# First attention stage: stacked operands taken through a DRAM scratch area, and one mask product per PSUM bank

### What is the reference?

```
qkv = layernorm(x) @ w_qkv + b_qkv          # 16 heads of 16 dims
scores = einsum('bhqd,bhkd->bhqk', q, k) * 16 ** (-0.5)
scores = where(mask, -inf, scores)          # heads 0-3: causal; heads 4-15: causal, 64 back
w = softmax(scores)
x = x + (w @ v) @ w_out + b_out
```

### Which lines change?

**Stacks.** The uses rk and rq go, with their products, their copies and the selection matrices. Instead SP stores `a_kh`, `a_kl`, `a_qh` and `a_ql` in four DRAM tensors `turned0` to `turned3` (`spill`, four transfers of 128 partitions by 512 for each half t of the heads), waits until they have landed, and reads them back into the right rows of `a_ks` and `a_qs` (`stack`, nine transfers for each half: three of 32x4x512 and six of 16x4x512). The zero rows of `a_qs` are set once at the start by DVE (L678 of the changed kernel; 96 partitions by 8192 elements), since no transfer ever writes them. The scale of 1/4, which lay in the selection, goes into the weights of q, which ACT scales once.

**Masks.** In an m use the products of the heads come first, and then one product of the identity with the mask, repeated over the heads by a zero stride, covers the bank. The columns that it streams are the same as before.

```diff
+                def spill(s, t):
+                    at_least(sp, stacked[t], STACK * s)
+                    at_least(sp, f_dve, ev(s, NF, at["k", t]))
+                    for i, part in enumerate((kh, kl, qh, ql)):
+                        sp.dma_start(turned[i][t * P:(t + 1) * P, :], part[:, t, :].bitcast(F32)).then_inc(spilled[t], 16)
+                def stack(s, t):
+                    at_least(sp, s_done, ev(s - 1, 2 * NU, 2 * t_last[2 * t + 1] + 1))
+                    at_least(sp, spilled[t], SPILL * (s + 1))
+                    for i, (k, q) in enumerate(((0, 2), (0, 3), (1, 2))):
+                        r = i * PAIR
+                        sp.dma_start(ks[r:r + PAIR, t * PT:(t + 1) * PT, :].bitcast(F32),
+                                     turned[k][t * P:(t + 1) * P, :].rearrange("(a c) n -> c a n", c=PAIR)
+                                     ).then_inc(stacked[t], 16)
+                        for j in range(2):
+                            sp.dma_start(qs[r + j * DH:r + (j + 1) * DH, t * HT + j:(t + 1) * HT:2, :].bitcast(F32),
+                                         turned[q][t * P:(t + 1) * P, :].rearrange("(a j d) n -> j d a n", j=2, d=DH)[j]
+                                         ).then_inc(stacked[t], 16)
...
                     if core:
+                        stack(s, 1)
                         m_rows(s, 1)
                     if tail:
                         at_least(sp, t_dve, summed)
                         sp.dma_start(rows, xres[:, 1 - par]).then_inc(x_stored, 16)
                         at_least(sp, x_stored, stored)
                     if front:
+                        if s < 0:
+                            sp.wait_ge(dve_ready, 2)
+                        spill(s + 1, 0)
+                        spill(s + 1, 1)
+                        stack(s + 1, 0)
                         m_rows(s + 1, 0)
                         clear(s + 1)
...
-                    elif kind == "rk":
-                        at_least(act, s_done, ev(s - 1, 2 * NU, 2 * t_last[k // 2] + 1))
-                        nc.scalar.copy(ks[0:ONES, k, :], src[0:ONES]).then_inc(f_act, 1)
...
+                            nc.scalar.activation(wraw[:, :, 0:H], wraw[:, :, 0:H], ACT.Copy, scale=DH ** -0.5).then_inc(w_scaled, 1)
+                            nc.scalar.activation(bq[:], bq[:], ACT.Copy, scale=DH ** -0.5).then_inc(w_scaled, 1)
...
-                nc.vector.memset(selz[:], 0.0).then_inc(dve_ready, 1)
-
+                nc.vector.memset(qs[0:ONES].bitcast(F32), 0.0).then_inc(dve_ready, 1)
...
-                    elif kind in ("rk", "rq"):
-                        c, t, a = kind[1], k // PT, k % PT
-                        hi, lo = (kh, kl) if c == "k" else (qh, ql)
-                        at_least(pe, f_dve, ev(s, NFD, dve_no[at[c, t]]))
-                        pe.matmul(dst[0:ONES, :], sel[c + "h"][:, a].rearrange("p b c -> p (b c)"), hi[:, t, :],
-                                  start=True, stop=False)
-                        ins = pe.matmul(dst[0:ONES, :], sel[c + "l"][:, a].rearrange("p b c -> p (b c)"), lo[:, t, :],
-                                        start=False, stop=True)
                     elif kind == "m":
                         heads, qb, k0, n = k
                         at_least(pe, q_masked, ev(s, HEADS, heads[-1]))
                         at_least(pe, k_half, ev(s, QT, heads[-1] // HT))
+                        nh = len(heads)
+                        o = dst[:, 0:nh * n].rearrange("p (h c) -> p h c", c=n)
+                        mask, c0 = (mask_g[:], n - P) if heads[0] < GLOBAL else (mask_l[:, BAND - n:BAND], 0)
                         for j, h in enumerate(heads):
-                            o = dst[:, j * n:(j + 1) * n]
-                            pe.matmul(o, qb16[:, h, qb * P:(qb + 1) * P], kb16[:, h // HT, k0:k0 + n],
-                                      start=True, stop=(h < GLOBAL))
-                            if h < GLOBAL:
-                                ins = pe.matmul(o[:, n - P:n], identb[:], mask_g[:], start=False, stop=True,
-                                                skip_group_check=True)
-                            else:
-                                ins = pe.matmul(o, identb[:], mask_l[:, BAND - n:BAND], start=False, stop=True)
+                            pe.matmul(o[:, j], qb16[:, h, qb * P:(qb + 1) * P], kb16[:, h // HT, k0:k0 + n],
+                                      start=(j == 0), stop=False, skip_group_check=True)
+                        ins = pe.matmul(o[:, :, c0:n], identb[:], mask.unsqueeze(1).to_broadcast([P, nh, n - c0]),
+                                        start=False, stop=True, skip_group_check=True)
...
                     if u == t_first[t]:
-                        by = [i for i in range(NF) if FRONT[i][0] in ("rk", "rq") and FRONT[i][1] // 2 == t]
-                        at_least(pe, f_act, ev(s, NFA, act_no[[i for i in by if by_act[i]][-1]]))
-                        if not all(by_act[i] for i in by):
-                            at_least(pe, f_dve, ev(s, NFD, dve_no[[i for i in by if not by_act[i]][-1]]))
+                        pe.wait_ge(stacked[t // 2], STACK * (s + 1))
```

More of the change, by code:

```diff
@@ L147, in rotation, with phase_a @@
     return bank, before
-def phase_a(nc, x_in, x_out, slots, w_qkv, b_qkv, w_out, b_out, nseq):
+def phase_a(nc, x_in, x_out, slots, turned, w_qkv, b_qkv, w_out, b_out, nseq):
     UNITS = units_of_scores()
@@ L168, in phase_a @@
              spread(9, 5.5, MAXG) + [(15, ("mT", 0))] + spread(13, 10.0, MAXL) + [(23, ("mT", 1))])
-    for p, slot in enumerate((15, 15, 16, 16, 18, 18, 21, 22)):
-        timed += [(slot, ("rk", p)), (slot, ("rq", p))]
-    BY_ACT = (1, 5, 7)
     timed.sort(key=lambda x: x[0])
@@ L177, in phase_a @@
     s_bank, s_before = rotation(2 * NU, 3)
[L178 to L181, removed]
     at = {use: i for i, use in enumerate(FRONT)}
@@ L206, in phase_a @@
         headmask = sb("headmask", [P, HT])
[L207 to L211, removed]
         wraw, oraw = sb("wraw", [P, KT, 3 * H]), sb("oraw", [P, KT, H])
@@ L259, in phase_a @@
         f_done = sem("f_done")
-        f_act = sem("f_act")
+        w_scaled = sem("w_scaled")
+        spilled, stacked = ([sem(n + "%d" % i) for i in range(QT)] for n in ("spilled", "stacked"))
         f_dve = sem("f_dve")
@@ L292, in phase_a @@
         W_DMAS = 16 * (4 + 2 * QT)
+        SPILL, STACK = 16 * 4, 16 * 9
         mt_at = [FRONT.index(("mT", g)) for g in range(2)]
@@ L436, in front_use @@
                     kind, k = FRONT[i]
-                    if kind in ("T", "q", "k", "rk", "rq") and not (kind == "rq" and not by_act[i]):
+                    if kind in ("T", "q", "k"):
                         at_least(act, f_done, ev(s, NF, i))
@@ L445, in front_use @@
                         dst, b = (qh, bq) if kind == "q" else (kh, bk)
-                        at_least(act, f_done, ev(s - 1, NF, NF - 1))
+                        at_least(act, spilled[k], SPILL * s)
+                        if kind == "k":
+                            at_least(act, k_half, ev(s - 1, QT, k))
                         nc.scalar.activation(dst[:, k, :], src, ACT.Identity, bias=b[:, k:k + 1]).then_inc(hi_done, 1)
-                    elif kind == "rk":
-                        at_least(act, s_done, ev(s - 1, 2 * NU, 2 * t_last[k // 2] + 1))
-                        nc.scalar.copy(ks[0:ONES, k, :], src[0:ONES]).then_inc(f_act, 1)
[L452 to L457, removed]
                 def mask_q(s, h):
@@ L601, in front_use @@
                     at_least(dve, f_done, ev(s, NF, i))
[L602 to L608, removed]
                     if kind == "v":
@@ L715, in front_use @@
                         if isinstance(s, int) and s == 0 and i == at["q", 0]:
[L716 to L717 removed]
+                            pe.wait_ge(dve_ready, 4)
+                        at_least(pe, f_dve, ev(s, NF, at["T", 1]))
                         w = slice(k * P, (k + 1) * P) if kind == "q" else slice(H + k * P, H + (k + 1) * P)
@@ L834, in body @@
                             fronts()
-                pe.wait_ge(w_ready, 14)
+                pe.wait_ge(w_ready, 12)
                 iterations(pe, body)
@@ L2884, in transformer_block @@
     made1 = [t[0:n * STEP * P, :] for t, n in zip(made[NG - 1:] + made[:NG - 1], STEPS1)]
-    phase_a(nc, x, x1, slots, w["w_qkv"], w["b_qkv"], w["w_out"], w["b_out"], nseq)
+    turned = [nc.dram_tensor("turned%d" % i, (H, SEQ), F32, kind="Internal").ap() for i in range(4)]
+    phase_a(nc, x, x1, slots, turned, w["w_qkv"], w["b_qkv"], w["w_out"], w["b_out"], nseq)
     with ExitStack() as ctx:
```

40 lines of the change are left out of this document (12 added, 28 removed).

### What does the profiler show before the change?

One profiled execution on the slowest core, in us unless ns is written; L12 is line 12 of the kernel. 1 busy time (PEld: TensorE's weight loads), 2 busy tenths in 40 slices (PEclk: granted clock), 3 DMA queues, 4 the chain that ended last, 5 costly groups with the idle time before them and its releaser, 6 DMA issues. The chain is left out here.

```text
span 2838.9 us, 52966 instructions
## 1 busy us (share of the span) xinstructions
PE 2468.8 (87%) x16640; PEld 1962.6 (69%) x16656; DVE 1939.0 (68%) x4957; ACT 1604.4 (57%) x3209; POOL 1373.2 (48%) x1593
## 2 busy tenths in 40 slices
PE   6988899889988688988999599999989579999983
PEld 3666666666666457877999477777767479888862
DVE  7677767776776387686556578888876645666754
ACT  4766666766766225555777345444434257666641
POOL 1333334333433244444754354577777345655566
PEclk9999999999999799998999799999999789999996
DMA  4112111211121336756998433454444378888884
GB/s 167 54 69 83 54 61 54 98 53 54 61 90 46 127 117 212 251 177 209 324 323 307 152 92 104 134 160 151 152 144 154 138 264 306 290 301 302 296 269 146
DMA packets 208230, 464.66 MB, mean 164 GB/s; under 512 B 26834, under 2 KB 118996, under 8 KB 206932
## 3 DMA queue, kind: packets, MB, share of 16 engines
q1 hardware_dynamic: 158804, 326.99, 33.7%
q0 software_dynamic: 49152, 134.28, 14.2%
HBM read 217.37 MB, written 243.27 MB: 162 GB/s over the span
## 5 line engine op out<-in xcount | busy, mean ns | idle before, releaser
L374 POOL TENSOR_SCALAR_AFFINE_SELECT a_pt<-a_pt 128x512 f32<-128x512 f32 (+1 forms) x320 | 173.9, 543 | 597.1 <-ACT a_pt L481 596.9
L1051 POOL DMA_INDIRECT slots<-f_xn,k_picks x256 | 262.6, 1026 | 241.5 <-PE f_Z L1559 90.8
L2640 POOL DMA_INDIRECT f_yg<-made,k_picks x256 | 254.9, 996 | 171.3 <-PE f_Z L2833 97.2
L622 DVE TENSOR_REDUCE a_mx<-a_FB 128x2 f32<-128x384 f32 (+4 forms) x512 | 274.5, 591 | 52.7 <-PE a_FB L747 37.0
L481 ACT ACTIVATE a_pt<-a_S 128x384 f32<-128x384 f32 (+3 forms) x640 | 254.7, 456 | 76.8 <-PE a_S L769 76.4
L1779 POOL DMA_INDIRECT k_yg<-made,k_picks x224 | 225.0, 1005 | 128.1 <-issue 61.1
L741 PE MATMUL a_FB<-a_kb,a_qb 128*128 128x192 bf16 (+4 forms) x1008 | 193.5, 255 | 69.1 <-issue 40.5
L1789 POOL DMA_INDIRECT slots<-b_staged,k_picks x192 | 194.9, 1015 | 78.3 <-issue 57.9
L741 PEld LDWEIGHTS a_FB<-a_kb,a_qb 128*128 128x128 bf16 x1024 | 98.9, 97 | 136.2 <-issue 68.2
L463 ACT ACTIVATE a_qb<-a_qh,a_headmask 128x512 bf16<-128x512 f32 x256 | 182.9, 731 | 0.0
L2765 DVE SCALAR_TENSOR_TENSOR f_cb<-f_yg,k_wall,f_cb 128x256 f32<-128x256 f32 x256 | 124.1, 485 | 85.9 <-DMA f_yg<-made,k_picks 78.8
(11 more groups left out here) (415 smaller groups left out, 6720.1 us busy)
## 6 DMA issues: line engine op xcount, KB each, us to landing
f_xg<-slots SPq DMA_DIRECT2D x164, 512.0 KB, 6.0
made<-f_ye SPq DMA_DIRECT2D x164, 512.0 KB, 4.1
slots<-a_zeros SPq DMA_DIRECT2D x16, 2560.0 KB, 9.2
a_xin<-in_x SPq DMA_DIRECT2D x16, 512.0 KB, 10.0
x_after_a<-a_xres SPq DMA_DIRECT2D x16, 512.0 KB, 2.9
f_wexp<-in_w_exp SPq DMA_DIRECT2D x8, 1024.0 KB, 11.7
normalised<-b_rxn SPq DMA_DIRECT2D x16, 512.0 KB, 3.6
f_xs<-normalised SPq DMA_DIRECT2D x16, 512.0 KB, 5.7
```

What stands on the lines that cost most here:

```text
L374: ins = nc.gpsimd.affine_select(out=v[:, :, 0:P], in_=v[:, :, 0:P], compare_op=ALU.is_ge, fill=0.0, base=0, pattern=[[0, nh], [1, P]], cha ...
L622: nc.vector.tensor_reduce(mx[:, heads[0]:heads[0] + nh, qb], src[:, 0:nh * n].rearrange("p (h c) -> p h c", c=n), AX.X, ALU.max).then_inc( ...
L1051: nc.gpsimd.indirect_dma_start(out=slots[GROUP1[s]][:, :], out_offset=bass.IndirectOffsetOnAxis(ap=picks[:, i:i + 1], axis=0), in_=xn[:, s ...
L2640: nc.gpsimd.indirect_dma_start(out=yg[:, b, k, :], out_offset=None, in_=made[s // BATCH][:, :], in_offset=bass.IndirectOffsetOnAxis(ap=pic ...
```

### How fast was the old version?

| | us |
|---|---|
| median of 3 runs | 2841.06 (2840.20 to 2847.95) |
| the profiled execution | 2840.67, span 2838.9 |
| PE busy over the span | 2468.8 (87%) |
| DVE busy | 1939.0 (68%) |
| ACT busy | 1604.4 (57%) |
| POOL busy | 1373.2 (48%) |
| the first stage's last store is issued at | 961.8 |

### What was expected?

PE was taken to set the pace in the first attention's loop, though not by streaming alone. A loop gain of 139 us less 4 at the start and 10 for one stop gave 125: 2841 to 2716 us, range 2690 to 2778.

### Did it help?

Faster: a run takes 5.3% less time than it did.

The changed kernel took 2694.8 us (median of 4 runs, 2692.6 to 2698.2) against 2844.5: the ratio is 0.947, with a 95% interval from 0.945 to 0.950. The forecast was 2716, in a range from 2690 to 2778.

The account below looks back on a forecast made before the run.

Parts of the forecast that it names:

- the stretch: First attention's loop, from the first rk use to a sequence's last turned maxima: 23.0 us, forecast 14.2.
- products: The 32 selection products of a turn on PE, 0.244 us each: their removal saves 7.8 us.
- gaps: Two PE stops a turn before m uses, waiting for ACT's bf16 queries behind copies: both go, 2 x 1.23 = 2.5 us.
- the new wait: PE's m uses waiting for DVE's reductions, now without rk and rq between: at most 2.4 us a turn, taken as 1.5.
- other idle time: PE's idle time in the stretch besides the gaps, 3.9 - 2.5 = 1.4 us, forecast to stay.
- the prediction's estimate of 11.7 us: Reads for slot 0 at the skill's rates: 3 x 262 KB at 189 GB/s, 6 x 131 KB at 104; still hidden.
- the first rival: Reads late by a few us each turn, PE stops at slot 0, for instance 4 us: 2776 us; chance 0.13.
- the slower one: SP's 17 transfers before slot 0 served one behind another, 2.0 us each: 2954 us; chance 0.05.
- the start: Once, DVE's clear of 8192 elements ahead of the first statistics: 3 to 7 us lost, taken as 4.
- the stop: Once, PE at slot 8 of iteration 0, maxima queued behind clears and nine reads: about 10 us (4 to 15).
- 139: Gain of the first attention's loop over 16 sequences, 8.7 us a turn: 139 us (101 to 165).
- the fourth rival: More than forecast: no new wait in the stretch, 10.3 us gained a turn, 2690 us; chance 0.10.

Follow-up runs that it names:

- its two variants: The kernel before with ACT making bf16 queries ahead of the copies from slot 8 (2810.6 us), and with only eight stores to DRAM scratch added (2843.1 us).

### Why was the prediction right, and where its sizes were off?

*The place and the mechanism hold.* Nearly the whole gain of a turn lies in the stretch that holds the rk and rq uses, which lost 11.1 of the 11.3 us.

*The turn before was mis-measured, and it made no difference to the gain.* I divided 826.4 us by 15 turns and got 55.1, and so set the stretch's end at 518.1 and its length at 23.0. The last two turns, without a front part, are short: the stores' steps there are 50.9 and 29.9 us. A full turn is 57.35 and the stretch 25.2; the four products from 518.94 on, which I thought inside, lay behind my end. But my gain was products plus gaps less the new wait, 7.8 + 2.5 - 1.5 = 8.8, and in it the length cancels: from the right one the same terms give 25.2 - 8.8 = 16.4 us after, and again a gain of 8.8. So it was luck that the stretch came out as 14.1 us, where I had said 14.2, and the turn as 46.07, where I had said 46.4: too short a stretch and too small a gain made up for each other.

*The term that was mis-sized is what the copies gave back.* The products were right: forecast 7.8 us a turn, 7.5 by putting them back. For the copies I put 1.0 us, the two gaps (2.5) less the new wait (1.5). The masks gave 0.2 a turn. Of the 11.3 us that leaves 3.6 for the copies: with the products put back and the masks merged, the turn stays 3.8 us under that of before.

The idle time can be followed wait by wait. The gaps took 2.46 with them; the order of ACT's work alone gave 2.0 of it. The waits for banks that copies held took 0.67 (0.46 at 518.94, 0.21 at 520.31), which I had left standing among "other idle time". The waits for the reductions grew by 1.06, from 1.40 to 2.46, where I put 1.5. That is 2.08 us of idle time less, instead of 1.0. PE's busy time fell by 9.05 us, 1.3 more than products and masks. A product that nothing follows is counted as busy to its modelled end, 0.25 us and not its step of 0.08, so each stop that goes takes some 0.17 us of busy time with it. With three stops instead of six that is 0.5 by my estimate; the other 0.8 us stay open.

*The masks*: forecast nothing; 0.2 a turn, some 10 us by the medians, of which the profiles explain a part. By its columns the merged product costs what I said: one of 384 columns takes PE on by 0.16 us (429.49 to 429.65), as two of 192 did at 0.08 each (504.86 to 504.94).

*The transfers are hidden, nearer to the edge than I said.* I reckoned with the 410 GB/s of the earlier trace rows; the stores reach 382, the reads 169. The Trainium skill ("SBUF — State Buffer", "Door 1: The DMA port swizzle") has 104 and 189 GB/s for 16 and 32 partitions, and these 169 lie between the two; the nine reads one after another at its figures, 1.57 MB in the prediction's estimate of 11.7 us, would be 134. With 2.1 MB of stores more, the cover is gone. So the first rival was closer than its 0.13 sounds, and the slower one falls: the 17 transfers overlap.

*The costs that come once*: forecast 4 for the start and 10 for the stop; by the rows 6.4 (19.0 against 12.6) and 16.2. Clearing away the second gave 15.4 us. The cause was as described, the local maxima behind 8.7 MB of clears and nine reads; the reads ran at less than half the rate that I used.

*The sum.* Forecast were 139 - 4 - 10 = 125 us. By the rows it is 16 x 11.3 = 181 (14 of these turns lie between the first and the last store, two ahead of them), less 6.4, less 16.2, less 10.2 behind the last store: 148. The gain was 42 us too small and the costs 19 too small, so the errors partly cancelled. The time lies within 5 us of the fourth rival's 2690, to which I gave 0.10, but not by its mechanism: it had no new wait.

*Open.* The stages behind the first, whose code is the same, took 1877.1 us in the kernel before, 1879.6 and 1881.0 in its two variants, and 1885.0 to 1895.6 in the nine profiles of kernels that read the scratch area back. I had no term for these 8 us and more. The stores and the scratch tensors alone bring at most 4 of them. The granted clock of these stages differs a little from profile to profile; whether it is the cause was not tried.

### What carries over to other kernels?

Take the period of a loop from two neighbouring turns in its middle, never from first and last event over the count. Forecast a gain by its own terms, one for each wait that goes, comes or grows, and don't take a length that comes true for a proof: an error in it can cancel one in the gain. Data that only has to change rows can leave the matrix engine by way of DRAM when its two trips fit into idle time, but look at what stands in that queue in the first turn, and count reads into few partitions at their own rate. An engine that sets the pace gives back what is taken off it plus the waits that its helpers' copies made, the short ones too, until the next engine's reductions are late.

### What did the runs show of the hardware?

- The same 2 KB packets ran at 382 GB/s from 128 partitions and at 169 GB/s into 16 and 32, both with the engines' share at full. Reads into 128 partitions, in rows of other lengths, ran at 410.
- TensorE's granted clock fell to 0.50 within a loop in which PE is busy 93% of the time, right behind two waits of about 0.9 us, for 3.4 us and in some turns only; turns without a fall have the same waits. Each such turn was 1.5 us longer.
- While GpSimd cleared 96x8192 elements (6.9 us), a VectorE TENSOR_SCALAR on 128x4 elements and the two operations behind it stood still until it ended, and a TENSOR_TENSOR of that size just before them did not (0.16 us). So moving the clear to the idle GpSimd took 6.9 us off VectorE and brought the first product only 0.7 us sooner (19.0 to 18.3).
